# Down projections of the second pair of token tiles by seven products, with their weights kept in DRAM

### What is the reference?

```python
xn = _layernorm(x)                                   # x: 1 x 2048 tokens x 512 features
q = k = xn @ Wqk + bqk
v = silu(xn @ Wv + bv); u = silu(xn @ Wu + bu)
q, kh = elu(heads(q)), elu(heads(k))                 # 16 heads of 32
kv = einsum('bhnd,bhne->bhde', kh, heads(v))
out = u * layernorm(einsum('bhnd,bhde->bhne', q, kv), ln_g, ln_b)
s = out @ Wo + bo
gated = silu(xn @ w_gate.T) * (xn @ w_up.T)          # hidden width 2048
g = silu(gated @ w_down.T)
return x + s * g
```

### What was edited?

In the first pair nothing changes in what TensorE computes, but the split parts of each chunk's down weights, and of four sums of their blocks, are stored to DRAM. In the second pair the first seven down projections load these operands, one half of the output columns after the other, and go by seven products a half: 42 matmuls in place of 48. The second half runs in the middle of the up group, after its third product, and the attention's step behind it. The factors on the side of h (T1 to T4) are formed by VectorE and GpSimd and split by ScalarE and GpSimd. VectorE adds 14 products where it added 8 blocks, partly to differences that are undone at the end (f_finish). The last chunk's down projection stays as it was, from parts loaded back. Gate, up and all other weights are still summed and split in both pairs. One snapshot buffer is merged with another, the bias of v is loaded twice, and the first y tile comes back to other buffers, earlier.

```diff
--- before.py
+++ after.py
...
+            def load_wd_second(c):
+                sp.wait_ge(f_ready, sums(NCP + c, 4))
+                load_sevens(c, 1, A11, A11, wd_loaded)
+                load_sevens(c, 1, S1, S3, wd_loaded)
+                sp.wait_ge(f_ready, sums(NCP + c, N_PROD))
+                load_sevens(c, 1, A12, A22, wd_rest_loaded)
+                load_sevens(c, 1, S4, S4, wd_rest_loaded)
...
+                    if p == 1 and c == NCP - 1:
+                        sp.wait_ge(w_split, splits(ring(LAST), 4))
+                        sp.dma_start(raw[:, :, :], w_o).then_inc(wo_loaded, 16)
+                        sp.dma_start(wsum[:, :, :].rearrange("p a n -> p (a n)"),
+                                     y_dram[0][:, 2:4, :].rearrange("p a n -> p (a n)")).then_inc(y_loaded[0], 16)
+                    if p == 1 and c >= 1:
+                        load_wd_second(c - 1)
+                        load_wd(c)
...
+            def h_sums(C):
+                c = C - NCP
+                b12, b21, b22 = (hb[:, i, :] for i in (BLOCK_12, BLOCK_21, BLOCK_22))
+                pool.wait_ge(h_done, 3 * C + 3)
+                pool.wait_ge(ht_sum_dve, c + 1)
+                pool.tensor_tensor(h_sum(T3), b22, b12, ALU.subtract).then_inc(ht_sum, 1)
+                pool.wait_ge(h_split, h_parts(C, 1))
+                pool.wait_ge(ht_sum, 3 * c + 1)
+                pool.tensor_tensor(h_sum(T2), b22, h_sum(T1), ALU.subtract).then_inc(ht_sum, 1)
+                h_sum_los(C, range(0, 2))
+                pool.wait_ge(h_split, h_parts(C, 3))
+                pool.wait_ge(ht_sum, 3 * c + 2)
+                pool.tensor_tensor(h_sum(T4), h_sum(T2), b21, ALU.subtract).then_inc(ht_sum, 1)
+                h_sum_los(C, range(2, 4))
+            def h_sum_los(C, which):
+                for n in which:
+                    op = H_SUMS[n]
+                    pool.wait_ge(ht_hi, 4 * (C - NCP) + n + 1)
+                    pool.tensor_tensor(h_operand(1, op), h_sum(op), f32(h_operand(0, op)), ALU.subtract).then_inc(ht_split, 1)
...
+            for j in range(0, GATE0 + 2):
+                weights(group(1, j))
+            weights(gate(1, 1))
+            for c in range(1, NCP):
+                weight_sums(up(1, c))
+                h_sums(NCP + c - 1)
+                weight_los(up(1, c))
+                if c < NCP - 1:
+                    weights(gate(1, c + 1))
+                if c % 2 == 1:
+                    power(NT + c // 2)
...
                     snapshot(gate(p, c))
+                    if p == 1:
+                        h_sum_his(C - 1, range(0, 3))
+                    else:
+                        down_sum_his(c - 1)
                     weight_his(up(p, c))
                     gate_silus(gate(p, c))
+                    if p == 1:
+                        h_sum_his(C - 1, range(3, 4))
                     if c < NCP - 1:
                         weight_his(gate(p, c + 1))
-                    elif p == 1:
-                        wo_his(range(0, NK - 1))
-                    else:
+                    elif p == 0:
                         x_op_his(range(0, 1))
                         wv_his(1, range(0, 4))
+                    down_his(C)
+                    snapshot(up(p, c))
+                    if p == 1 and c < NCP - 1:
+                        load_raw_up(c + 1)
                     if p == 1 and c % 2 == 0:
                         zgs(c // 2 - 1)
...
+                if by_seven(C):
+                    dve.wait_ge(h_done, 3 * C + 3)
+                    dve.wait_ge(h_split, h_parts(C, 2))
+                    dve.tensor_tensor(h_sum(T1), hb[:, BLOCK_12, :], hb[:, BLOCK_11, :], ALU.subtract)\
+                       .then_inc(ht_sum_dve, 1)
                 h_lo_part(C, 3, BLOCK_21)
-                h_lo_part(C, 4, BLOCK_12)
+                if not by_seven(C):
+                    h_lo_part(C, 4, BLOCK_12)
...
+            def f_add_seven(C, g_):
+                c11, c12_, c21_, c22_ = (f[:, n, :] for n in (g_, NK + g_, 2 + g_, NK + 2 + g_))
+                for n, (b, dst, first) in enumerate(((0, c22_, True), (2, c22_, False), (3, c22_, False), (1, c22_, False),
+                                                     (0, c11, True), (2, c12_, True), (3, c21_, True))):
+                    dve.wait_ge(f_ready, sums(C, 7 * g_ + n + 1))
+                    if C == NCP and first:
+                        dve.tensor_copy(dst, bank[4 + b][:, :]).then_inc(f_added, 1)
+                    else:
+                        dve.wait_ge(f_added, sums(C, 7 * g_ + n) if not first else sums(C, 0))
+                        dve.tensor_tensor(dst, dst, bank[4 + b][:, :], ALU.add).then_inc(f_added, 1)
+            def f_finish():
+                dve.wait_ge(f_added, sums(2 * NCP - 1, 0))
+                for g_ in range(2):
+                    c12_, c21_, c22_ = (f[:, n, :] for n in (NK + g_, 2 + g_, NK + 2 + g_))
+                    dve.tensor_tensor(c12_, c22_, c12_, ALU.subtract).then_inc(f_final, 1)
+                    dve.tensor_tensor(c21_, c22_, c21_, ALU.subtract).then_inc(f_final, 1)
...
+                    if by_seven(C - 1):
+                        f_add_seven(C - 1, 0)
+                        u_sums(up(p, c))
+                        f_add_seven(C - 1, 1)
+                    else:
+                        for n in range(8):
+                            f_add(C - 1, n)
...
-            def run_group(gamma):
+            def run_group(gamma, meanwhile=None):
...
+                if meanwhile:
+                    meanwhile()
...
+            def project_down_by_seven(C, g_):
+                c = C - NCP
+                steps = ((0, A11, "B11"), (2, S3, T3), (3, S1, T1), (1, S2, T2), (0, A12, "B21"), (2, S4, "B22"), (3, A22, T4))
+                if g_ == 0:
+                    pe.wait_ge(h_split, h_parts(C, 3))
+                    pe.wait_ge(wd_loaded, 80 * c + 16)
+                    if c == 0:
+                        pe.wait_ge(kv_added, 1 + NT)
+                else:
+                    pe.wait_ge(wd_loaded, 80 * (c + 1))
+                for n, (b, op, ho) in enumerate(steps):
+                    if g_ == 1 and n == 4:
+                        pe.wait_ge(wd_rest_loaded, 64 * (c + 1))
+                    if g_ == 0 and ho in H_SUMS:
+                        pe.wait_ge(ht_split, 4 * c + H_SUMS.index(ho) + 1)
+                    if g_ == 0 and n < 4 and c >= 1:
+                        pe.wait_ge(f_added, drained(C - 1, b))
+                        if c % 2 == 1:
+                            pe.wait_ge(z_normal, NB * ((c - 1) // 2 + 1))
+                        elif c >= 2:
+                            pe.wait_ge(zg_done, NK * (c // 2 - 1) + b + 1)
+                    elif g_ == 1 and n < 4:
+                        pe.wait_ge(f_added, sums(C, (5, 6, 7, 4)[n]))
+                    elif n >= 4:
+                        pe.wait_ge(f_added, sums(C, 7 * g_ + n - 3))
+                    product(bank[4 + b][:, :], (wd_block(0, op), wd_block(1, op)),
+                            (h_operand(0, ho), h_operand(1, ho)), n < 4, True, n >= 4).then_inc(f_ready, 1)
...
-                    if p == 1 and c % 2 == 0:
-                        transpose_z(c // 2 - 1, C - 1)
-                    run_group(up(p, c))
+                    if p == 0:
+                        project_down(C - 1)
+                        run_group(up(p, c))
+                        continue
+                    def rest_of_down():
+                        project_down_by_seven(C - 1, 1)
+                        if c % 2 == 1:
+                            attend(c // 2, C - 1)
+                        else:
+                            transpose_z(c // 2 - 1, C - 1)
+                    project_down_by_seven(C - 1, 0)
+                    run_group(up(p, c), rest_of_down)
```

More of the change, by code:

```diff
@@ L147, in build @@
         d_split = sem("d_split")
+        ds_sum = sem("ds_sum")
+        ds_hi = sem("ds_hi")
+        ds_split = sem("ds_split")
+        ht_sum = sem("ht_sum")
+        ht_sum_dve = sem("ht_sum_dve")
+        ht_hi = sem("ht_hi")
+        ht_split = sem("ht_split")
+        f_final = sem("f_final")
         prod_done = sem("prod_done")
@@ L246, in raw_v, with by_seven, sevens, sums @@
             return raw_slot(v_ring(p) + k // 2)[:, k % 2, :]
+        def by_seven(C):
+            return NCP <= C < 2 * NCP - 1
+        def sevens(C):
+            return min(max(C - NCP, 0), NCP - 1)
+        def sums(C, n):
+            return 8 * C + 6 * sevens(C) + n
+        def h_parts(C, n):
+            return 4 * C - sevens(C) + n
+        def drained(C, i):
+            return sums(C, (12, 11, 13, 14)[i] if by_seven(C) else NK + i + 1)
+        def wd_plain(lo, u):
+            return wd[:, (2 * lo + u) * TILE:(2 * lo + u + 1) * TILE]
+        def wd_block(lo, op):
+            return wd_sevens()[:, lo, op, :]
+        def wd_sevens():
+            return wd[:, 0:2 * N_PROD * P].rearrange("p (l a n) -> p l a n", l=2, a=N_PROD)
```

(137 more changed lines are left out.)

162 lines of the change are left out of this document (108 added, 54 removed).

### Where does the old version spend its time?

How to read it: one execution, slowest core, us unless ns; L and a number is a source line. 1 busy time by engine, 2 the same in 40 slices (tenths; PEclk the granted TensorE clock), 3 DMA queues, 4 the chain that set the end, 5 groups by cost and what they waited for, 6 DMA issues and landing times.

```text
span 697.8 us, 10084 instructions
## 1 busy us (share of the span) xinstructions
PE 688.5 (99%) x3666; PEld 572.0 (82%) x3666; DVE 461.3 (66%) x702; ACT 304.0 (44%) x538; POOL 397.8 (57%) x398
## 2 busy tenths in 40 slices
PE   8999999999999999999999999999999999999997
PEld 7878888888887888878888888888888888888786
DVE  6796364666579468688463375866677576758864
ACT  4578844325243342535586641534144433523330
POOL 4577777576375757462848776544563646513341
PEclk9999999999999999999999999999999999999999
DMA  7115320822101121111145531016104310523682
GB/s 250 37 62 200 133 91 31 292 84 78 61 31 61 62 90 61 31 42 50 61 150 211 185 147 63 31 51 221 61 31 124 149 61 31 180 98 142 228 302 106
DMA packets 23968, 76.43 MB, mean 110 GB/s; under 512 B 3440, under 2 KB 3440, under 8 KB 20976
## 3 DMA queue, kind: packets, MB, share of 16 engines
q1 hardware_dynamic: 23920, 75.79, 30.8%
HBM read 57.94 MB, written 17.83 MB: 109 GB/s over the span
## 4 chain that ended last, share of the span: by engine, by line
PE 88%; DVE 9%; issue 2%; DMA 0%; ACT 0%; POOL 0%; DVEq 0%
PE bank L1314 28%; PE bank L1316 28%; PE bank L1315 28%; PE bank L1474 2%; PE bank L1427 1%; DVE f L1194 1%; DVE rb L1096 1%; PE bank L1483 1%; DVE stats L900 1%; PE bank L1438 1%; DVE xb_lo L1217 1%; DVE ra L952 1%; DVE xt_lo L1000 1%; PE bank L1331 1%; DVE g L1227 0%
## 5 line engine op out<-in xcount | busy, mean ns | idle before, releaser
L498 POOL TENSOR_TENSOR wop_lo<-raw,wop_hi 128x512 fp32r<-128x512 f32 x80 | 85.2, 1066 | 142.1 <-ACT wop_hi L611 134.3
L1314 PE MATMUL bank<-xt_hi,wop_hi 128*128 128x512 f32 x352 | 137.3, 390 | 1.0 <-DVE u L1058 0.8
L1316 PE MATMUL bank<-xt_hi,wop_lo 128*128 128x512 f32 x352 | 137.0, 389 | 0.0
L1315 PE MATMUL bank<-xt_lo,wop_hi 128*128 128x512 f32 x352 | 137.0, 389 | 0.0
L1194 DVE TENSOR_TENSOR f<-f,bank 128x512 f32<-128x512 f32 x112 | 76.6, 686 | 60.2 <-PE bank L1316 60.0
L1314 PE MATMUL bank<-xb_hi,wop_hi 128*128 128x512 f32 x272 | 107.2, 394 | 0.6 <-DVE xb_lo L1217 0.5
L1315 PE MATMUL bank<-xb_lo,wop_hi 128*128 128x512 f32 x272 | 105.9, 389 | 0.0
L1316 PE MATMUL bank<-xb_hi,wop_lo 128*128 128x512 f32 x272 | 105.9, 389 | 0.0
L498 POOL TENSOR_TENSOR wop_lo<-wsum,wop_hi 128x512 fp32r<-128x512 f32 x80 | 104.5, 1328 | 0.0
L1316 PE MATMUL bank<-h_hi,wd_lo 128*128 128x512 f32 x256 | 99.6, 389 | 0.0
L1314 PE MATMUL bank<-h_hi,wd_hi 128*128 128x512 f32 x256 | 99.6, 389 | 0.0
(11 more groups left out here) (122 smaller groups left out, 1126.5 us busy)
## 6 DMA issues: line engine op xcount, KB each, us to landing
raw<-in_w_in SPq DMA_DIRECT2D x40, 512.0 KB, 4.1
raw_down<-in_w_down SPq DMA_DIRECT2D x16, 512.0 KB, 3.4
q_dram<-rb SPq DMA_DIRECT2D x4, 1024.0 KB, 5.4
ra<-q_dram SPq DMA_DIRECT2D x4, 1024.0 KB, 7.2
ra<-u_dram SPq DMA_DIRECT2D x4, 1024.0 KB, 4.9
y_dram<-ra SPq DMA_DIRECT2D x3, 1024.0 KB, 9.3
f<-in_x SPq DMA_DIRECT2D x8, 256.0 KB, 7.2
raw<-in_w_v SPq DMA_DIRECT2D x4, 512.0 KB, 4.8
```

The costliest lines, as they stand in the source:

```text
L498: pool.tensor_tensor(wop(wop_lo, gamma, op, ops), src, f32(wop(wop_hi, gamma, op, ops)), ALU.subtract)\
L1314: pe.matmul(out, w[0], a[0], start=first, stop=False, skip_group_check=onto)
L1315: pe.matmul(out, w[0], a[1], start=False, stop=False, skip_group_check=onto)
L1316: return pe.matmul(out, w[1], a[0], start=False, stop=last, skip_group_check=onto)
```

### What were the times without the change?

| what | before |
|---|---|
| time, median of 3 runs | 699.77 us |
| the profiled execution's own time | 699.65 us |
| span of the profiled execution | 697.8 us |
| TensorE (PE) busy, of the span | 688.5 us, 99% |
| VectorE (DVE) busy | 461.3 us, 66% |
| GpSimd (POOL) busy | 397.8 us, 57% |
| ScalarE (ACT) busy | 304.0 us, 44% |
| 400 to 650 us of the span: PE, DVE, ACT, POOL busy | 250.00, 167.76, 89.42, 126.86 us |
| granted TensorE clock, mean | 1.00 |

### What happened to the run time?

The edit cost 4.4% of the run time.

| what | before | after |
|---|---|---|
| time, median | 699.76 us (699.65 to 699.95, 4 runs) | 729.87 us (729.12 to 733.76, 4 runs) |
| ratio, 95% interval | | 1.0442 (1.0426 to 1.0458) |
| span of the profiled execution | 697.8 us | 727.3 us |

A forecast was written before the change was run, and what follows sets the result against it. The prediction took TensorE to bound the kernel where the change acts (250.00 of 250 us busy). Sum: 699.8 - 9.7 (matmuls saved) + 18 (late additions) + 8 (last turn) + 2 (subtractions) = 718 us, range 703 to 732.

The forecast's parts named there:

- The saving: Second pair, seven of eight down projections: 48 to 42 matmuls each, so 42 matmuls of 0.23 us leave the path, 9.7 us.
- The chain from GpSimd to the fifth product, 3 us a turn, 18 us: Down projection's second half: TensorE's fifth product waits for VectorE's late first addition, 3 us a turn, six turns, 18 us.
- 22 us against 19 us: From h's difference: VectorE's first addition of the second half after about 22 us, TensorE at its fifth product after about 19.
- 16.8 us on GpSimd and about 1 us for T4's rounding: Parts of the about 22 us to that addition: 16.8 us on GpSimd, about 1 us waiting for ScalarE's rounding of T4.
- The last turn, about 8 us: The second half's down weights queue behind Wo and half of y, issued after the last weight split: about 8 us more.
- The four subtractions at the end, 2 us: Four subtractions at the end of the kernel add about 2 us.
- The strongest way to faster, 690 us: Second pair: GpSimd and the queue stay just ahead of TensorE, 690 us remain; faster by over 0.2% given chance 0.10.

### Why was the prediction right in direction and short in size?

The kernel became slower by 30.1 us (699.76 to 729.87 us); forecast were 718 us, 703 to 732.

**Main cause, shown.** In six turns of the second pair TensorE waits before the fifth product of the second half of the down projection, because VectorE stands waiting for ScalarE's snapshot of the up group, which ScalarE takes only behind the rounding of the next gate weights, whose sums GpSimd forms late. The second halves of those turns took 22.9 us over full pace. Moving the snapshot ahead of those roundings brought 14.7 us back (715.17 us), and letting VectorE add first brought as much (714.46 us). In the last turn TensorE waited 7.5 us for down weights queued behind Wo and y; issuing them first brought 6.6 us (723.26 us), and both edits together 25.7 us (704.17 us).

**The saving.** 42 matmuls of 0.23 us leave the path, 9.7 us: right. The starts of the matmuls show 9.5 us, and the waits ate more than that.

**The chain from GpSimd to the fifth product, 3 us a turn, 18 us.** The order of the engines was read rightly, and the wait it named, 22 us against 19 us, came as 20.6 us against 18.0 us in the turn looked at (counted from the end of VectorE's T1 sum at 521.05 us). The term was too small in two ways. Behind the wait of 2.7 us, the products and the attention's step that follow lose 0.9 to 1.4 us more to late additions or to a low clock, so a turn loses 3.6 to 4.1 us: 22.9 us. And the first halves lose 4.0 us, most of it at GpSimd's low part of T2, which the sum left out. Together 26.9 us for 18.

**16.8 us on GpSimd and about 1 us for T4's rounding.** Right: in the turn looked at GpSimd worked from 521.19 to 538.07 us, 16.9 us, with no pause over 0.15 us; the longest stands before the low part of T4, for T4's rounding. The prediction spoke of GpSimd's added work as the burden; the runs show that this work and the path over the gate group to T4's rounding were equally long (529.28 and 529.35 us). With the three sums of h moved to VectorE, GpSimd had about 4 us less to do, and the wait did not change (12.9 us in five turns with and without them), because GpSimd then stood for T4's rounding, which comes only behind the gate activations; the kernel took 749.44 us, as VectorE's added passes made TensorE wait 14.0 us in the gate groups. With that rounding moved ahead as well, the waits for additions were gone, and the kernel took 717.84 us. What the rounding alone would bring, with the sums left on GpSimd, was not tried.

**The last turn, about 8 us.** Right: 7.7 us of waiting. Behind it 1.8 us were lost at the lower clock, which no term held.

**The four subtractions at the end, 2 us.** Wrong: no time of theirs shows. VectorE makes them from 676.3 to 678.8 us, beside TensorE's last plain down projection, which took 11.0 us for the 10.9 us of full pace; and from the last three output projections to the end both kernels take 36.9 us.

**Left out: the first pair.** The second pair started 1.9 us later. TensorE waited 2.0 us at the change of pairs for a low part of x, whose pass on VectorE took 3.40 us where the pass of that size before the wait in the kernel before took 1.21 us. This was seen in the trace, not tried.

In the profiled execution, 29.5 us longer than before, the sum came out about 11 us short by terms too small or missing: 4.9 us in the second halves, 4.0 us in the first halves, about 1.5 us in the last turn, 1.9 us before the second pair and 0.9 us in small gaps and the saving, against 2 us for the subtractions that cost nothing.

**The strongest way to faster, 690 us,** asked that GpSimd and the queue stay just ahead. Even with the two large waits taken out, 704.17 us were measured: 6.4 us over full pace in the first halves, 3.6 us in the up groups and a start 3.75 us later than before stood against the 9.5 us.

### What carries over to other kernels?

A stage that saves the bounding engine 1.4 us a turn is worth it only where the other engines' in-order programs don't put a late step ahead of an early need: follow one turn through all of them, from what TensorE waits for back to the first step that could have been done earlier. Before giving work to another engine, look what the loaded engine would wait for next: GpSimd was busy with hardly a pause, yet moving three sums off it gained nothing at the wait, as the rounding on ScalarE that it needed next ended no earlier than its own work (529.35 and 529.28 us), and the kernel became 19.6 us slower; with that rounding put elsewhere as well it was 12.0 us faster than the kernel after. A load that waits for something late holds up all that stand behind it in its queue.

### What did the runs show of the hardware?

**VectorE and GpSimd slow each other where VectorE has two SBUF inputs.** With the snapshot moved first, VectorE's four products of the y tile (both inputs in SBUF) fell together with GpSimd's weight sums (VectorE's row first, then GpSimd's):

```profile
468.91 4.63 DVE L1479 TENSOR_TENSOR ra<-ra,rb 128x512 f32<-128x512 f32 x4 [0.55 <-ACT rb L1036]
```

```profile
468.82 0.73 POOL L629 TENSOR_TENSOR wsum<-raw 128x256 f32<-128x256 f32 x1
469.52 1.18 POOL L630 TENSOR_TENSOR wsum<-raw 128x256 f32<-128x256 f32 x1
```

In the kernel after the change, where those sums had ended over a microsecond before, the same four took 2.63 us, and a sum 0.73 to 0.84 us on average. By the trace it is what made the up group's last product late in the even turns once the larger wait was gone. The whole trace of the kernel after shows the same: VectorE's 128x512 two-operand passes with both inputs in SBUF took 0.68 to 0.70 us where GpSimd was idle (109 of them) and 0.68 to 1.80 us, 1.03 us on average, where it was busy (60); those with an input in PSUM took at most 0.69 us beside a busy GpSimd (313). The Trainium skill, GPSIMD Engine Reference, section "Specifications", states that GpSimd's SBUF interfaces are shared with VectorE, with contention for VectorE instructions that have two SBUF inputs; these rows agree, 4.63 for 2.63 us and 1.18 for 0.73 us. It would also fit the pass of 3.40 us at the change of pairs, which ran beside a sum of GpSimd's.

**A wait of TensorE can cost more than itself.** After the wait of 7.5 us in the last turn the granted clock was 0.53 over 4.1 us, and 1.8 us more were lost; after a wait of 2.5 us at the change of pairs, in the run with the snapshot first, it was 0.54 over the 3 us from 315 us on. After five of the six waits of 2.6 us in the turns it stayed at full level; after the sixth it was 0.65 for 3.5 us.
